# A graph-attention kernel whose opening loads and first tiles are put in another order

### What does this kernel compute?

```python
def layer_0(h, adj, a_0, a_1, a_2, a_3):
    alpha = full(adj.shape, -9e15)
    for k, a in enumerate((a_0, a_1, a_2, a_3)):
        s = leaky_relu(einsum('bnd,bmd->bnm', h * a, h), 0.2)
        alpha = where(adj == k + 1, s, alpha)
    return einsum('bnm,bmd->bnd', softmax(alpha), h)

def layer_1(x, adj, in_proj_w, in_proj_b, out_w, out_b):
    mask = where(adj[0] == 0, -1e9, 0.0)
    q, k, v = split(x @ in_proj_w.T + in_proj_b, 3)      # 4 heads of 32
    attn = softmax(q @ k.T / sqrt(32) + mask)
    return (attn @ v) @ out_w.T + out_b

x = layernorm(x + layer_0(x, adj, ...))
x = layernorm(x + layer_1(x, adj, ...))
```

### Which lines change?

In words, by engine. SyncE: the separate block that loads six constants and waits for them is gone. Only `a` is loaded ahead of x; adj of tile 0 follows the four lots of the first graph, then the fifth lot, the weights and adj of tile 1. Stores of the lots' queries go out as steps 0 to 2 of the tile loop run; lot 0's queries are not stored at all. TensorE: the lots are turned into different PSUM banks (two halves of `blocks`, `misc`, `av`, and `av` again for the fifth, after the first scores), and tiles 0 to 3 are scored with queries straight from `lot_q[0]` in SBUF. Scores of tile 0 wait, half by half, for two lots of keys. ScalarE reads each lot twice out of PSUM (high part, scaled copy) and casts the scaled copy; VectorE makes the low part of the keys from PSUM; the low part of the queries is made by GpSimd, except that of lot 0, which VectorE makes. VectorE makes layer 1's mask of tile 0 ahead of tile 0's maximum. In layer 1, SyncE issues the load of x1 ahead of the four loads of q, and the mask ahead of the last one. The general version of layer 0, not run with these inputs, takes its semaphores in another way.

```diff
-        @block.sync
-        def _(sp):
-            for dst, src in (("a", "a"), ("w_qkv", "w_qkv"), ("w_out", "w_out"), ("b_qk", "b_qk"),
-                             ("b_v", "b_v"), ("b_out", "b_out")):
-                sp.dma_start(c[dst][:], io[src]).then_inc(loaded, 16)
-            sp.wait_ge(loaded, 6 * 16)
-            sp.wait_ge(scaled, 1)
...
+                def store_lot(j):
+                    sp.wait_ge(lot_cast, j + 1)
+                    sp.wait_ge(lot_rest, j)
+                    b, at = divmod(j * LOT * P, N)
+                    sp.dma_start(dram["xt"][b, :, 2:PARTS, at:at + LOT * P], lot_q[j][:].bitcast(F32)).then_inc(
+                        lot_stored[j], 16)
+                    if j == NT // LOT:
+                        sp.wait_ge(lot_lo, LOTS)
+                        sp.dma_start(dram["xt"][b, :, 0:2, at:at + LOT * P], lot_x[:].bitcast(F32)).then_inc(lot_stored[j], 16)
...
+                    if at == 0:
+                        store_mask1(1)
+                        load_adj(3, 1)
+                        store_mask1(2)
                     if at is None or at < TILES - 4:
                         load_adj(i + 4, p)
+                    if at is not None and at + 2 < LOTS:
+                        store_lot(at + 2)
...
+                sp.dma_start(c["a"][:], io["a"]).then_inc(a_loaded, 16)
                 for j in range(NT // LOT):
                     tiles = slice(j * LOT, (j + 1) * LOT)
                     sp.dma_start(xv[0][:, tiles, :], x_tiles[tiles].rearrange("t p d -> p t d")).then_inc(lot_loaded[j], 16)
+                load_adj(0, 0)
                 sp.dma_start(t[1][:, 0:LOT * P].rearrange("p (t d) -> p t d", d=D),
                              x_tiles[NT:NT + LOT].rearrange("t p d -> p t d")).then_inc(lot_loaded[-1], 16)
-                load_adj(0, 0)
+                for name in ("w_qkv", "b_qk", "b_v", "w_out", "b_out"):
+                    sp.dma_start(c[name][:], io[name]).then_inc(c["loaded"], 16)
                 load_adj(1, 1)
-                for j in range(LOTS):
-                    b, at = divmod(j * LOT * P, N)
-                    sp.wait_ge(lot_done, (j + 1) * 2)
-                    parts = slice(2 if b == 0 else 0, PARTS)
-                    sp.dma_start(dram["xt"][b, :, parts, at:at + LOT * P],
-                                 lot[j % 2][:, parts].bitcast(F32)).then_inc(prep_stored[j % 2], 16)
-                    if j == 0:
-                        sp.wait_ge(prep_stored[0], 16)
-                        load_q(0, 0, 1, lot=True)
-                        load_q(1, 1, 1, lot=True)
+                store_lot(1)
                 store_mask1(0)
                 load_adj(2, 0)
-                for p in range(2):
-                    sp.wait_ge(prep_stored[p], LOTS_IN[p])
-                load_q(2, 0, 2, lot=True)
-                store_mask1(1)
-                load_adj(3, 1)
-                store_mask1(2)
-
+                load_q(HELD, 0, 1)
+                load_q(HELD + 1, 1, 1)
                 graph(0, 0)
...
+                def split_lot(j):
+
+                    pool.wait_ge(lot_cast, j + 1)
+                    nc.gpsimd.tensor_tensor(lot_q[j][:, 1, :], lot_f[j % (LOTS - 1)][:], lot_q[j][:, 0, :].bitcast(F32),
+                                            ALU.subtract).then_inc(lot_rest, 1)
+
+                for j in range(1, LOTS - 1):
+                    split_lot(j)
                 extreme(0, 0)
+                split_lot(LOTS - 1)
...
+                    held = static(i) and i < HELD
+                    if half == 0 and not held:
+                        pe.wait_ge(q_loaded[p], 16 * (n - HELD // 2))
+                    if half == 0 and not (static(b) and b == 0):
+                        pe.wait_ge(graph_loaded[buf], (b + buf) * (2 * GROUPS * 8))
+                    if static(i) and i == 0:
+                        pe.wait_ge(lot_cast, 1)
+                        pe.wait_ge(lot_first, 1)
+                        pe.wait_ge(lot_hi, half * 2 + 2)
+                        pe.wait_ge(lot_lo, half * 2 + 2)
                     if not (static(i) and i == 0):
                         pe.wait_ge(part_done, i * 2 + (half - 1))
                     for s, (q_part, x_part) in enumerate(((0, 0), (0, 1), (1, 0))):
                         for bank in range(2):
                             at = half * HALF + bank * BANK
-                            last = nc.tensor.matmul(scores[:, at:at + BANK], q[p][:, q_part, :],
+                            last = nc.tensor.matmul(scores[:, at:at + BANK],
+                                                    lot_q[0][:, q_part, i * P:(i + 1) * P] if held else q[p][:, q_part, :],
...
+                def turn_lot(j):
 
                     pe.wait_ge(lot_loaded[j], 16)
-                    if j:
-                        pe.wait_ge(lot_copied, 2 * j - 1)
+                    if j == LOTS - 1:
+                        pe.wait_ge(lot_lo, j)
                     for k in range(LOT):
                         tile = xv[0][:, j * LOT + k, :] if j < GROUPS else t[1][:, k * P:(k + 1) * P]
-                        last = nc.tensor.transpose(misc[:, k * P:(k + 1) * P], tile, c["ident"][:])
+                        last = nc.tensor.transpose(lot_banks[j][:, k * P:(k + 1) * P], tile, c["ident"][:])
                     last.then_inc(lot_turned, 1)
-                pe.wait_ge(lot_done, NT // LOT * 2)
-                for i in range(2):
-                    for half in range(2):
-                        score(i, i, 0, 0, 1, half)
+
+                for j in range(LOTS - 1):
+                    turn_lot(j)
+                for half in range(2):
+                    score(0, 0, 0, 0, 1, half)
+                turn_lot(LOTS - 1)
+                for half in range(2):
+                    score(1, 1, 0, 0, 1, half)
...
-                def scale_lot(j):
-
-                    act.wait_ge(lot_copied, 2 * j + 1)
-                    if j:
-                        act.wait_ge(lot_done, j * 2)
-                    if j >= 2:
-                        act.wait_ge(prep_stored[j % 2], j // 2 * 16)
-                    nc.scalar.activation(lot_f[:], lot_x[j % 2][:], ACT.Copy, scale=c["a"][:, 0:1]).then_inc(lot_scaled, 1)
-                    act.wait_ge(lot_scaled, j * 2 + 1)
-                    nc.scalar.activation(lot[j % 2][:, 2, :], lot_f[:], ACT.Copy).then_inc(lot_scaled, 1)
-
-                for j in range(LOTS):
-                    scale_lot(j)
-                    if j == 2:
-                        make_mask(0, 0, 1)
-                    if j == 3:
-                        make_mask(1, 1, 1)
+                def read_lot(j):
+
+                    act.wait_ge(lot_turned, j + 1)
+                    if j == 0:
+                        act.wait_ge(a_loaded, 16)
+                    if j == LOTS - 1:
+                        act.wait_ge(lot_first, 1)
+                    hi = xt[0][:, 0, j * LOT * P:(j + 1) * LOT * P] if j < NT // LOT else lot_x[:, 0, :]
+                    nc.scalar.activation(hi, lot_banks[j], ACT.Copy).then_inc(lot_hi, 1)
+                    nc.scalar.activation(lot_f[j % (LOTS - 1)][:], lot_banks[j], ACT.Copy,
+                                         scale=c["a"][:, 0:1]).then_inc(lot_scaled, 1)
+
+                def cast_lot(j):
+
+                    act.wait_ge(lot_scaled, j + 1)
+                    nc.scalar.activation(lot_q[j][:, 0, :], lot_f[j % (LOTS - 1)][:], ACT.Copy).then_inc(lot_cast, 1)
+
+                read_lot(0)
+                cast_lot(0)
+                for j in range(1, LOTS - 1):
+                    read_lot(j)
+                make_mask(0, 0, 1)
+                cast_lot(1)
+                make_mask(1, 1, 1)
+                cast_lot(2)
                 probabilities(0, 0, True)
+                cast_lot(3)
+                read_lot(LOTS - 1)
+                cast_lot(LOTS - 1)
                 make_mask(2, 0, 2)
+                act.wait_ge(c["loaded"], 5 * 16)
+                nc.scalar.mul(c["b_q"][:], c["b_qk"][:, 0:1], Q_SCALE).then_inc(b_q_done, 1)
...
-                def split_lot(j):
-
-                    if j < NT // LOT:
-                        hi, lo = (xt[0][:, part, j * LOT * P:(j + 1) * LOT * P] for part in range(2))
-                    else:
-                        hi, lo = (lot[j % 2][:, part, :] for part in range(2))
-                    dve.wait_ge(lot_turned, j + 1)
-                    nc.vector.tensor_copy(lot_x[j % 2][:], misc[:]).then_inc(lot_copied, 1)
-                    dve.wait_ge(lot_copied, 2 * j + 1)
-                    nc.vector.tensor_copy(hi, lot_x[j % 2][:]).then_inc(lot_copied, 1)
-                    dve.wait_ge(lot_copied, 2 * j + 2)
-                    nc.vector.tensor_tensor(lo, lot_x[j % 2][:], hi.bitcast(F32), ALU.subtract).then_inc(lot_done, 1)
-                    dve.wait_ge(lot_scaled, j * 2 + 2)
-                    nc.vector.tensor_tensor(lot[j % 2][:, 3, :], lot_f[:],
```

(83 more changed lines are left out.)

### What did one profiled run look like?

How to read it: one execution, slowest core, us unless ns; L and a number is a source line. 1 busy time by engine, 2 the same in 40 slices (tenths; PEclk the granted TensorE clock), 3 DMA queues, 4 the chain that set the end, 5 groups by cost and what they waited for, 6 DMA issues and landing times.

```text
span 3330.6 us, 110099 instructions
## 1 busy us (share of the span) xinstructions
PE 3215.6 (97%) x35734; PEld 2748.8 (83%) x35734; DVE 2734.8 (82%) x6181; ACT 2707.9 (81%) x3852; POOL 671.9 (20%) x1547
## 2 busy tenths in 40 slices
PE   5999999999999969999999999999999999999999
PEld 4889999999999957887887887887887887887887
DVE  6877777777777748888888888888888888888887
ACT  4677777777777749998998998998998998998997
POOL 2544444444444420000000000000000000000000
PEclk8999999999999989999999999999999999999999
DMA  6988888888979752132123114114114114114111
GB/s 220 296 260 263 243 260 249 265 259 245 270 236 272 232 136 65 57 80 73 53 64 90 56 54 97 56 52 101 53 53 101 53 58 96 57 52 98 56 53 37
DMA packets 506579, 447.27 MB, mean 134 GB/s; under 512 B 52848, under 2 KB 462960, under 8 KB 490096
## 3 DMA queue, kind: packets, MB, share of 16 engines
q1 hardware_dynamic: 506480, 446.25, 46.3%
HBM read 325.72 MB, written 120.32 MB: 134 GB/s over the span
## 4 chain that ended last, share of the span: by engine, by line
PE 59%; issue 3%; DVE 0%; DMA 0%; ACT 0%; SPq 0%; POOL 0%; DVEq 0%; POOLq 0%
PE l_blocks_ L1753 28%; PE l_av_ L1769 15%; PE l_scores_ L1737 14%; PE l_misc_ L1784 2%; PE l_misc_ L1778 0%; DMA l_keys_<-kept_stacks 0%; ACT l_t_ L1829 0%; DVE l_pt_ L1888 0%; SPq L1622 0%; POOL l_rstd_ L1715 0%; DMA l_q_<-kept_stacks 0%; DVE l_t_ L1877 0%; ACT l_pt_ L1834 0%; DVE l_z_ L1910 0%; SPq L1629 0%
## 5 line engine op out<-in xcount | busy, mean ns | idle before, releaser
L1877 DVE CUSTOM_DVE_ANT_0 l_t_<-l_scores_,l_mask_ 128x1024 f32<-128x1024 f32 x1024 | 1222.1, 1214 | 39.4 <-DMA l_mask_<-kept_mask 18.2
L1753 PE MATMUL l_blocks_<-c_ident,l_t_ 128*128 128x128 f32 x8192 | 1177.6, 276 | 37.5 <-DVE l_pt_ L1888 33.7
L1753 PEld LDWEIGHTS l_blocks_<-c_ident,l_t_ 128*128 128x128 f32 x8192 | 923.2, 141 | 300.7 <-ACT l_pt_ L1834 177.0
L1834 ACT ACTIVATE l_pt_<-l_blocks_ 128x512 f32<-128x512 f32 x1536 | 855.3, 592 | 233.2 <-PE l_blocks_ L1753 233.1
L1829 ACT ACTIVATE l_t_<-l_t_,l_neg_max_ 128x2048 f32<-128x2048 f32 x512 | 1024.0, 2000 | 23.8 <-DVE l_neg_max_ L1883 23.8
L1737 PE MATMUL l_scores_<-l_keys_,l_q_ 96*128 96x512 f32 x2048 | 734.5, 440 | 21.8 <-DMA l_keys_<-kept_stacks 20.2
L1769 PE MATMUL l_av_<-l_pt_,l_v_ 128*32 128x128 f32 x16384 | 558.7, 278 | 0.0
L507 PE MATMUL l_av_<-l_xv_,l_pt_ 128*128 128x128 f32 x4096 | 521.6, 276 | 0.0
L1888 DVE COPY l_pt_<-l_blocks_ 128x512 f32<-128x512 f32 x512 | 354.3, 692 | 194.0 <-PE l_blocks_ L1753 192.9
L1769 PEld LDWEIGHTS l_av_<-l_pt_,l_v_ 128*32 128x32 f32 x16384 | 420.2, 110 | 87.2 <-issue 86.4
L507 PEld LDWEIGHTS l_av_<-l_xv_,l_pt_ 128*128 128x128 f32 x4096 | 489.3, 192 | 0.1
(11 more groups left out here) (79 smaller groups left out, 2233.8 us busy)
## 6 DMA issues: line engine op xcount, KB each, us to landing
l_adj_<-adj SPq DMA_DIRECT2D x128, 1024.0 KB, 6.1
l_mask_<-kept_mask SPq DMA_DIRECT2D x128, 512.0 KB, 3.5
kept_stacks<-l_qk_ SPq DMA_DIRECT2D x384, 128.0 KB, 3.7
kept_xt<-l_prep_ SPq DMA_DIRECT2D x127, 256.0 KB, 6.2
l_q_<-kept_stacks SPq DMA_DIRECT2D x1536, 16.0 KB, 1.6
l_keys_<-kept_stacks SPq DMA_DIRECT2D x96, 256.0 KB, 5.2
l_q_<-kept_xt SPq DMA_DIRECT2D x128, 128.0 KB, 2.2
kept_x1v<-l_x1v_ SPq DMA_DIRECT2D x128, 128.0 KB, 4.1
```

The source lines that it names most:

```text
L1753: last = nc.tensor.transpose(blocks[:, (g % 2) * BANK + k * P:(g % 2) * BANK + (k + 1) * P], t[:, h, m * P:(m + 1) * P], c["ident"][:])
L1834: nc.scalar.activation(pt[p][:, h, g * BLOCKS:(g + 1) * BLOCKS, :].rearrange("p m n -> p (m n)"), blocks[:, (g % 2) * BANK:(g % 2 + 1) * B ...
L1877: nc.vector.tensor_tensor_reduce(out=t[:, h, cols], in0=scores[:, cols], in1=mask[p][:, cols], scale=1.0, scalar=-3.0e38, op0=ALU.add, op1 ...
```

### What were the times without the change?

| what | value |
|---|---|
| median of 3 runs | 3333.23 us |
| the profiled execution, its own time | 3332.5 us |
| its span | 3330.6 us |
| TensorE busy, of the span | 3215.6 us (97%) |
| VectorE, ScalarE, GpSimd busy | 82%, 81%, 20% |
| TensorE in the chain that ended last | 59% of the span |
| six loads of constants issued | 0.73 to 3.49 us |
| first load of x issued | 5.71 us |
| first transpose of x | 8.70 us |
| last lot's last part (VectorE L755) starts | 28.38 us |
| first leak (L707) starts | 32.15 us |
| loads of x_in for tile 0 issued; its transpose (L469) | 44.74 us; 51.08 us |
| last operation of layer 0 on VectorE (L803) | 1218.10 us |
| first load, first scores of layer 1 | 1225.77 us, 1235.11 us |

### What did the forecast say?

TensorE was taken to bound the kernel from about 60 us, waits before that. Tile 3's scores at 34 to 38 us against 59.32 give 21 to 25 us, less 1 to 3 for late masks: 3312 us, range 3304 to 3321.

### Faster or slower?

The kernel now needs 1.3% less time.

The changed kernel takes 3289.88 us (median of 4 runs, 3288.41 to 3290.29) against 3333.78 us before (4 runs beside it, 3330.52 to 3336.53). The ratio is 0.9868, 95% interval 0.9851 to 0.9885: 1.3% faster, 44 us. The profiled execution took 3288.41 us, its span is 3286.5 us.

The account below looks back on a forecast made before the run.

Parts of the forecast that it names:

- The step that failed: Layer 1: its mask was waited for once, for the first tile, whose load is not moved; sooner x1 and mask give nothing.
- The head's mechanism: Before about 60 us the kernel waits on constants, lots' splitting in one PSUM bank and q's DRAM trip; 21 to 25 us.
- the chain: Head: VectorE's maxima, leaks and layer 1's mask for tiles 0 and 1 set the pace, ending near 26 us.
- The term for masks that come late: Head: 1 to 3 us taken off the gain, because adj moves 1 MB per tile and DMA is already 0.81 busy.
- the head's gain is kept whole: After about 60 us TensorE sets the pace, so the end moves by as much as the first regular step.

### Why was the prediction wrong?

**The main cause.** At each of the seven switches from one graph of layer 1 to the next, x1 (layer 0's output, needed for the residual) was loaded behind twelve loads of keys. GpSimd waited for it in order, with a small operation that VectorE and TensorE needed queued behind, and TensorE stood for 33.7 us in all. The change loads x1 ahead of them, and the waits are gone.

The forecast was 3312 us, 21 us less; measured were 3289.88 us, 44 us less. Three quarters of the gain came from layer 1, where the forecast had nothing. With layer 1's new order of loads alone the kernel took 3307.09 us (ratio 0.9911), with the load of x1 alone moved ahead 3303.04 us (0.9909), with the rebuilt head alone 3323.69 us (0.9966).

**The step that failed** is the one for layer 1: its mask was waited for only once, for the first tile, whose load is not moved, and so loading x1 and mask sooner was taken to give nothing. For the mask it is right: moved alone it made the kernel slower (3348.76 us, 1.0035). For x1 it had no row. The mask's wait was looked up; who waits for x1 was not, and there the trace of before had 420.8 us in 30 waits of GpSimd. Most of that is harmless: GpSimd is busy for 20% of the span, and TensorE's list has only seven long waits that go back to it. At those seven, where a graph ends, x1 is issued behind twelve key loads and the residual starts 6.1 to 6.8 us after that issue (median of all x1 loads: 1.8), GpSimd's root of a norm stands behind the residual that waits for it, VectorE waits for the root (5.22 us at one switch), its copy of a transposed block comes late and TensorE stands for 4.60 us. The page of before showed the end of this chain all along: "37.5 <-DVE l_pt_ L1888 33.7" in the line of layer 1's transposes, which is 33.7 us of TensorE waiting for VectorE's copy.

**What shows it.** With only GpSimd's two operations exchanged, so that the root goes ahead of the residual, and every load in its old place, the kernel took 3296.26 us against 3328.97 on the same chip (0.9904): as much as from moving the load. VectorE's wait for the root in layer 1 fell from 40.4 to 2.0 us, and TensorE's 33.7 us of waits for VectorE's copy were gone. So it is neither the late data nor a crowded DMA as such, but in-order queues (GpSimd's, then VectorE's) passing a harmless wait on to operations that others need. The Trainium skill, "TensorE: Matmul & The Clock Gate", section "Architectural detail: the array is 16× 32×32, not 1× 128×128", says that GpSimd is strictly first in, first out on each of its Q7 cores, and VectorE strictly so as well; the trace agrees: the root, whose input was there at 1754.8 us, started at 1760.79, 0.41 us behind the start of the residual. For the late landing the Trainium skill's "DMA: Bandwidth & Descriptors", section "Queues, rings and completion order", says that on each DMA engine descriptors are taken in the order of their ring; the trace agrees as far as x1 goes, 6.1 us from issue to residual behind the key loads against a median of 1.8 from issue to landing, but what one DMA engine did was not looked at.

**The sum for layer 1.** Per graph 33.7 / 7 = 4.8 us of waiting are saved, and (34.3 - 20.2) / 7 = 2.0 us of waits for keys come in, together 2.8 us; a graph became 4.7 us shorter. The other 1.9 us are about what the lower clock behind the wait had cost: from the four transposes behind the wait to the next scores TensorE took 3.9 to 4.8 us before, 4.4 on average of the seven switches, and 2.50 us for the same operations after the change. At one switch four transposes took 1.03 us instead of 0.60, one transpose 0.42 instead of 0.27, 32 matmuls 1.94 instead of 1.08 and eight transposes 1.33 instead of 1.09, with a granted clock of 0.50 from 1764 to 1766 us.

**The head's mechanism was right in the main, its size was not.** The constants, the single PSUM bank and the trip of q through DRAM were taken to be what the head waits for; all three were removed together, none was tested by itself, and first scores moved from 25.96 to 10.48 us (10 to 12 forecast), the first leak from 32.15 to 16.94 us. That the first scores fell into the forecast is in part luck: x was issued 3.3 us sooner (2.39 us instead of 5.71), not 4.5, and transposed from 5.48 us on, not 4.2, while only five of ScalarE's eleven reads and casts came ahead of what the first scores waited for. Tile 3's scores came at 43.45 us, not at 34 to 38. VectorE was forecast to be the chain up to there, but it stood 8.68 us itself, up to 41.05 us. The term for masks that come late, 1 to 3 us, was mis-sized (tile 3 came 5 to 9 us late): ScalarE waited 9.03 us for the adj of tile 3, because VectorE made layer 1's mask of tile 1 only behind tile 1's leak, and that buffer's next load had to wait for it; TensorE stood for 10.70 us. With that one VectorE operation moved ahead of tile 1's maxima, TensorE's wait shrank to 3.09 us and tile 3's scores came at 36.75 us; the ratio to the kernel before stayed at 0.9868, so whether this reaches the end is open.

**That the head's gain is kept whole failed too**, by 4 us: the lead over the kernel before was 15.4 us at tile 4 and 11.1 at tile 5. Shortly before, the changed kernel has two stores of 512 KB of the last lot (issued at 54.23 and 54.68 us) together with an adj of 1 MB (53.80 us) in its queue; the x_in of the step that scores tile 5 was issued at 63.64 us and TensorE waited 3.82 us for it, up to 68.19 us. That these stores are the reason was read from the order of issues and not tested. From there on the lead stayed, 11.0 us at the end of layer 0, and the head alone gave 11 us at the end.

**The range** of 3304 to 3321 us was built on the head alone, and the measured time lies 14 us below it. Two errors stood against each other: 10 us too much for the head (21 forecast, 11 measured) and 33 us too little for layer 1 (none forecast); 33 - 10 is the 23 us between the forecast gain of 21 and the measured one of 44.

### What carries over to other kernels?

When a load is moved, look up who waits for it, and then what stands behind that wait in the same in-order queue; a mostly idle engine can still hold the one small operation on which the busy engine's chain depends. A wait that occurs once per outer iteration (seven times, 33.7 us) hardly shows in shares, but it shows in the list of waits with its count. Put operations whose inputs come from a load behind those that others need at once, and put small urgent loads ahead of a burst of large ones.

### What did the runs show that was not expected?

- Two different repairs, x1 issued sooner (0.9909) or the root ahead of the residual with x1 as late as before (0.9904), give the same; either is enough.
- A mask load of 512 KB put ahead of the last part of the burst of loads, with x1 still behind, made the kernel 0.35% slower (0.21% to 0.5%): the seven waits grew from 33.7 to 44.5 us. In its trace, 7.2 of the 23.2 us stand at the end of layer 0 already, which the edit does not touch.
- 4.60 us of idle TensorE were followed by 4 us at a mean granted clock of 0.60; 1.69 us of idle at the same switch after the change were followed by a clock of 1.00.
- Layer 0 without the new head ended at 1218.10 us in the trace of before, at 1220.53 with layer 1's new order, at 1219.15 with x1 moved, at 1225.30 with the mask moved, and at 1214.98 with GpSimd's order changed, though its code is the same in all five; why is open. Differences of a few us between traces of different kernels therefore prove little without a marker inside the stretch concerned.
- From that marker to the end of the span, layer 1 took 2112.5 us before, 2086.8 with its new order alone, 2081.5 with x1 alone moved, 2077.5 with GpSimd's order changed, 2079.4 with the whole change, and 2128.5 with the mask alone moved. So the gain of the x1 load and that of GpSimd's order are layer 1's own.
